# Pooling on one core: every second step's even product moves from VectorE to ScalarE and GpSimd

## The chip, the cores and the metric

One core of one Trainium2 chip runs the whole layer. The time is device microseconds (us) of one execution; a kernel is told by the median of its runs. The engines are TensorE (PE in the rows), VectorE (DVE), ScalarE (ACT), GpSimd (POOL) and SyncE (SP).

## The reference, cut to what matters

An input of 128 batches, 64 features and 750 times is pooled over windows of eight times, with a softmax inside each window; the 94 tokens of each batch then pass an attention layer and a small expert layer. The change is in the pooling alone:

```python
xp = x.reshape(B, F, nw, k).transpose(0, 2, 3, 1)          # k = 8, time padded to 752
scores = jnp.einsum('bwkf,of->bwko', xp, w) + b
weights = jax.nn.softmax(scores, axis=2)
pooled = jnp.sum(xp * weights, axis=2)                     # 94 tokens of 64 features
h = pooled
h = h + attn(layernorm(h), ...)                            # q, k, v rows; QR; three kinds of attention
h = h + ffn(layernorm(h), ...)                             # routed experts
```

## The kernel before

Two batches lie on the 128 partitions at a time (64 features each) and are called a pair; there are 64 pairs, in four groups of 16. `pool_project` (L288) does the pooling, the first layer norm and the q, k, v projection. It is written out by hand, one list of instructions for each engine, with semaphores between them, so each engine does its work strictly in the order of its own list.

Its unit is the step `i`, of 32, with an even and an odd pair. `x_g` holds two groups of pairs of 752 numbers for each partition, and the softmax weights of a group stand in `parts` as bf16 pieces. In a step:

- TensorE `spread` (L376) spreads the even pair's weights over the 64 features into banks 0 and 1 of `ps_spread` (four matmuls, L385), later the odd pair's into banks 2 and 3. Before it overwrites a bank it waits until the pair of the step before was taken from it. Behind a spread it computes some scores of the next group (L50), in the first ten of a group's sixteen spreads and not in the last group.
- The even pair: VectorE `product` (L577, L580) multiplies x by the weights straight from PSUM, in place, and `pooled(i, 0)` (L582, L584) sums each window of eight into `tokens`.
- The odd pair: ScalarE `odd_weights` (L488, L492) copies the weights from PSUM to `w_odd`, GpSimd (L549) multiplies x by them in place, and VectorE `pooled(i, 1)` sums, one step later.

Four pairs make a chunk, of 16; each is worked on in a later pair of steps. For chunk c, `centre` on TensorE is in step 2c+3 (odd), `squares` on ScalarE (L499, L500) in the same step, and in step 2c+4 (even): `variance` and `rows(c, 0)` on TensorE (L403, L414), `deviation` on ScalarE (a square root, L506), `inverse` on VectorE (L597), `rows_out(c, 0)` on VectorE (four instructions, L609), then, after VectorE's sums of the odd pair of the step before and the even pair of this step, `rows_out(c, 1)`. `grams` on TensorE (L426), `grams_out` on ScalarE and `gram_sum` on GpSimd (L536, L538, L540) are in step 2c+5 (odd). In an even step VectorE's list is therefore:

```python
                if i < STEPS:
                    product(i)
                c = chunk_at(i, 4)
                if c is not None:
                    inverse(c)
                    rows_out(c, 0)
                if 1 <= i <= STEPS:
                    pooled(i - 1, 1)
```

and behind that `pads`, `pooled(i, 0)` and `rows_out(c, 1)`. The softmax of the next group (`softmax`, `parted`) lies in the steps with `i % 8` of 4, 5 and 6: ScalarE and VectorE by turns, with an Exp on ScalarE (L482) at the end of step 4, a copy to bf16 ("hi", L455) at the end of step 5, and "mid" (L461, L463) in step 6; GpSimd does "rest" (L458) and "lo" (L466). The square root and the Exp need different tables on ScalarE, so a table load (ACT_TABLE_LOAD) stands ahead of the first of each after the other: ahead of L506 in steps 4, 6, 14 and 22.

Of the kernel before, what the change touches and what calls it, by code (L numbers as in the profile page):

```python
# [25 lines left out]
TP = N * WIN  # L26
# [261 lines left out]
def pool_project(nc, x, x_g, x_in, ps_score, tokens, gram, v_dram, qk_dram, top_dram, qk_rows, rows_in, k):  # L288
# [3 lines left out]
    STEPS = PAIRS // 2  # L292
    with ExitStack() as ctx:
        names = ("lo_zero scores_done scores_out maxima shifted exps sums_done inv_done weights_done hi_done rest_done "
                 "mid_done mid_moved lo_done spread_done even_done even_pooled odd_out odd_done odd_pooled "
                 "ready cent_done squared kept var_done std_done rstd_done tok_done gram_done gram_out gram_owned gram_halved gram_summed")
        s = {n: ctx.enter_context(sem("p_" + n)) for n in names.split()}
        stored = [ctx.enter_context(sem(f"stored{a}")) for a in range(2)]
# [11 lines left out]
        stat = sb("stat", [64, 3, N // 2])  # L310
        parts = sb("parts", [128, 2, 2, HALF], BF16)
        w_odd = sb("w_odd", [128, 2, TP])
        sq = sb("j_sq", [128, CP, NP])
        xc = sb("j_xc", [128, CP, NP])
        std = sb("j_std", [NP, 2 * CP])
# [11 lines left out]

        def halves(view):
            return view.rearrange("p (a t) -> p a t", a=2)

        def chunk_at(i, begun):

# [36 lines left out]
        @block.tensor  # L369
        def _(pe):  # L370
            def score(g, n):
                mm = score_pair(pe, x_g, x_in, ps_score, k, g % 2, n, g // 2)
                if n == GP - 1:
                    mm.then_inc(s["scores_done"], 1)

            def spread(g, n):  # L376
                if n == 0:
                    if g < NG - 1:
                        pe.wait_ge(s["scores_out"], g + 1)
                    pe.wait_ge(s["mid_moved"], g + 1)  # L380
                    pe.wait_ge(s["lo_done"], g + 1)
                pe.wait_ge(s["odd_out" if n % 2 else "even_done"], g * HP + n // 2)
                for half in range(2):
                    for part in range(2):
                        mm = pe.matmul(ps_spread[:, 2 * (n % 2) + half, 0:HALF], k["pair_sel"][:, half, n, :], parts[:, g % 2, part, :],  # L385
                                       start=(part == 0), stop=(part == 1))
                mm.then_inc(s["spread_done"], 1)
                if g < NG - 1:
                    for ahead in AHEAD[n]:
                        score(g + 1, ahead)  # L390

            def centre(c):
                pe.wait_ge(s["ready"], c + 1)
                if c:
                    pe.wait_ge(s["std_done"], c)
                    pe.wait_ge(s["gram_out"], c)
                pe.matmul(ps_c[:, 0:W], k["cent_w"][:], tokens[:, span(c, CP), :].rearrange("p r m -> p (r m)"),
                          start=True, stop=True).then_inc(s["cent_done"], 1)

            def variance(c):  # L400
                pe.wait_ge(s["kept"], c + 1)
                for r in range(CP):
                    mm = pe.matmul(ps_c[0:NP, W + 2 * r:W + 2 * r + 2], sq[:, r, :], k["mean_w"][:, 0:128:64], start=True, stop=True)  # L403
                mm.then_inc(s["var_done"], 1)

            def rows(c, h):
                if h:
                    pe.wait_ge(drained[0], c + 1)
                elif c:
                    pe.wait_ge(drained[1], c)  # L410
                for e in range(2):
                    for b in range(2):
                        own_rows = slice(64 * b, 64 * b + 64)
                        mm = pe.matmul(ps_tok[:, b, 192 * e:192 * e + 192], xc[own_rows, 2 * h + e, :],  # L414
                                       k["w_tok"][own_rows, b, :], start=True, stop=True)
                mm.then_inc(s["tok_done"], 1)

            def grams(c):
                for h in range(2):
                    pe.wait_ge(drained[h], c + 1)  # L420
                pe.wait_ge(s["std_done"], c + 1)
                for r in range(CP):
                    for b in range(2):
                        for j in range(4):
                            part = tok[0:N, c % 2, r, b, 32 * j:32 * j + 32]
                            mm = pe.matmul(ps_c[32 * j:32 * j + 32, 64 * r + 32 * b:64 * r + 32 * b + 32], part, part,  # L426
                                           start=True, stop=True)
                mm.then_inc(s["gram_done"], 1)

            pe.wait_ge(s["lo_zero"], 1)  # L430
            for i in range(STEPS + 4):
                if i < STEPS:
                    spread(i // HP, 2 * (i % HP))
                c = chunk_at(i, 4)
                if c is not None:
                    variance(c)
                    rows(c, 0)
                c = chunk_at(i, 5)
                if c is not None:
                    grams(c)  # L440
                if i < STEPS:
                    spread(i // HP, 2 * (i % HP) + 1)
                c = chunk_at(i, 4)
                if c is not None:
                    rows(c, 1)
                c = chunk_at(i, 3)
                if c is not None:
                    centre(c)
# [20 lines left out]
        def _(act):  # L469
            def softmax(g, part):  # L470
# [14 lines left out]
                if part == 3:  # L485
                    parted(act, g, "mid")

            def odd_weights(i):  # L488
                act.wait_ge(s["spread_done"], 2 * i + 2)
                if i >= 2:  # L490
                    act.wait_ge(s["odd_done"], i - 1)
                act.activation(halves(w_odd[:, i % 2, :]), ps_spread[:, 2:4, 0:HALF], ACT.Copy).then_inc(s["odd_out"], 1)  # L492
# [21 lines left out]
            for part in range(4):  # L514
                softmax(0, part)
            for i in range(STEPS + 4):
                c = chunk_at(i, 5)
                if c is not None:
                    grams_out(c)
                c = chunk_at(i, 4)  # L520
                if c is not None:
                    deviation(c)
                if i < STEPS:
                    odd_weights(i)
                c = chunk_at(i, 3)
                if c is not None:
                    squares(c)
                if i < STEPS - HP:
                    for part in {4: (0, 1), 5: (2,), 6: (3,)}.get(i % HP, ()):
                        softmax(i // HP + 1, part)  # L530

        @block.gpsimd
        def _(pool):
            def gram_sum(c):
                pool.wait_ge(s["gram_out"], c + 1)
                pool.tensor_tensor(own[:], own[:], k["mask4"][:].unsqueeze(1).unsqueeze(3).broadcast_to([128, 2 * CP, 4, D]), ALU.mult).then_inc(s["gram_owned"], 1)  # L536
                pool.wait_ge(s["gram_owned"], c + 1)
                pool.tensor_tensor(own[:, :, 0:2], own[:, :, 0:2], own[:, :, 2:4], ALU.add).then_inc(s["gram_halved"], 1)  # L538
                pool.wait_ge(s["gram_halved"], c + 1)
                pool.tensor_tensor(gram[:, span(c, 2 * CP), :], own[:, :, 0, :], own[:, :, 1, :], ALU.add).then_inc(s["gram_summed"], 1)  # L540

            pool.memset(parts[64:128, :, 1, :], 0.0).then_inc(s["lo_zero"], 1)
            parted(pool, 0, "rest")
            parted(pool, 0, "lo")
            for i in range(STEPS + 4):
                if i < STEPS:
                    odd = x_g[:, (i // HP) % 2, 2 * (i % HP) + 1, :]
                    pool.wait_ge(s["odd_out"], i + 1)
                    pool.tensor_tensor(odd, odd, w_odd[:, i % 2, :], ALU.mult).then_inc(s["odd_done"], 1)  # L549
                c = chunk_at(i, 5)  # L550
                if c is not None:
                    gram_sum(c)
                if i < STEPS - HP and i % HP == 5:
                    parted(pool, i // HP + 1, "rest")
                if i < STEPS - HP and i % HP == 6:
                    parted(pool, i // HP + 1, "lo")

        @block.vector
        def _(dve):
# [20 lines left out]
                dve.tensor_tensor(halves(even), halves(even), ps_spread[:, 0:2, 0:HALF], ALU.mult).then_inc(s["even_done"], 1)  # L580

            def pooled(i, odd):  # L582
                dve.wait_ge(s["odd_done" if odd else "even_done"], i + 1)
                dve.tensor_reduce(tokens[:, 2 * i + odd, 0:N], x_g[:, (i // HP) % 2, 2 * (i % HP) + odd, :].rearrange("p (w k) -> p w k", k=WIN),  # L584
                                  AX.X, ALU.add).then_inc(s["odd_pooled" if odd else "even_pooled"], 1)

# [27 lines left out]
            softmax(0, 0)  # L614
            softmax(0, 1)
            for i in range(STEPS + 4):
                if i < STEPS:
                    product(i)
                c = chunk_at(i, 4)
                if c is not None:  # L620
# [921 lines left out]
```

## Time and profile before

| | |
|---|---|
| median of 3 runs | 875.92 us (872.6 to 876.63) |
| the profiled execution | 875.29 us, of which the span of the trace is 873.4 us |
| busy over the span | PE 88%, PEld 65%, DVE 81%, ACT 52%, POOL 59% |
| granted TensorE clock over the span | 0.941 of full |
| first and last even product (L580) start at | 36.8 and 202.3 us |
| sixteen `inverse` (L597) start from, to | 51.6 and 217.4 us |

Times are us from the start of the span. In a row of a timeline the first number is the start, the second the duration, and the bracket at the end says how long the engine had been idle before it and who ended that. Busy shares are of the window named; a busy PE is not PE at its peak, since matmul ends are modelled.

### The profile page before, as it was taken

The numbers are of one execution on the slowest core, as the hardware profiler recorded it, in microseconds if no ns is written. First come the engines' busy times: TensorE is split into PE (matmuls) and PEld (weight loads), VectorE is DVE, ScalarE is ACT, GpSimd is POOL, SyncE is SP. The second block draws the span as 40 slices with busy tenths as digits, with TensorE's granted clock in tenths as the row PEclk, the third lists the DMA queues.
The fourth block names the chain that finished last, engine by engine and source line by source line (L and its number), as shares of the span: only waits on it lengthen the run. The fifth ranks groups of instructions, "written<-read, shape, count | busy, mean of one in ns | idle before, by whom it ended". The sixth has DMA issues, their size and how long they took to land.

```text
span 873.4 us, 39834 instructions
## 1 busy us (share of the span) xinstructions
PE 765.1 (88%) x16837; PEld 566.1 (65%) x16837; DVE 709.7 (81%) x1376; ACT 452.7 (52%) x943; POOL 515.0 (59%) x580
## 2 busy tenths in 40 slices
PE   3478898776695799999999999999999999799994
PEld 2245454444575577777777787777777877466663
DVE  4387878775598499999999999999999999767762
ACT  2362434322344365555565566655656556477773
POOL 3244444443000688888888888888888887222220
PEclk9798879878698699999999999999999999999998
DMA  8756662662580222222222222222222221011111
GB/s 291 294 170 199 201 193 65 131 129 59 156 146 2 63 65 67 65 71 67 73 64 65 65 64 64 64 66 66 73 73 65 64 64 45 1 24 30 28 29 33
DMA packets 89198, 77.63 MB, mean 89 GB/s; under 512 B 37145, under 2 KB 79708, under 8 KB 89052
## 3 DMA queue, kind: packets, MB, share of 16 engines
q1 hardware_dynamic: 88524, 73.83, 29.4%
q8 instruction: 131, 2.15, 1.0%
q10 hardware_dynamic: 528, 1.54, 0.5%
q14 instruction: 15, 0.12, 0.0%
HBM read 59.23 MB, written 13.04 MB: 83 GB/s over the span
## 4 chain that ended last, share of the span: by engine, by line
PE 50%; DVE 11%; issue 3%; ACT 1%; POOL 0%; POOLq 0%; ACTq 0%; DVEq 0%
PE ps_dot L1091 10%; PE ps_m L1115 8%; PE ps_a L1141 7%; PE ps_a L1133 7%; PE ps_a L1227 4%; DVE row_max_o L1351 3%; DVE row_max_e L1353 3%; PE ps_a L1104 3%; DVE row_max L1339 2%; DVE sums L1371 2%; PE ps_m L1077 2%; PE ps_a L1212 2%; PE ps_dot L1184 1%; PE ps_a L1235 1%; PE ps_m L1121 1%
## 5 line engine op out<-in xcount | busy, mean ns | idle before, releaser
L1270 ACT ACTIVATE sq<-ps_dot 128x376 f32<-128x376 f32 x384 | 165.2, 482 | 152.3 <-PE ps_dot L1091 144.3
L1091 PE MATMUL ps_dot<-q_st,k_blk 64*64 64x94 f32 x6144 | 170.5, 249 | 1.1 <-ACT sq L1270 0.8
L1091 PEld LDWEIGHTS ps_dot<-q_st,k_blk 64*64 64x64 f32 x6144 | 134.6, 134 | 53.0 <-issue 28.9
L1028 POOL TENSOR_TENSOR half<-prob 128x564 f32<-128x564 f32 x64 | 75.6, 1182 | 61.3 <-ACT prob L1265 61.3
L1013 POOL TENSOR_TENSOR v_blk<-v_rep,vmask 128x384 f32<-128x384 f32 x128 | 106.8, 856 | 7.1 <-PE ps_m L1121 5.2
L549 POOL TENSOR_TENSOR x_g<-x_g,w_odd 128x752 f32<-128x752 f32 x32 | 57.0, 1780 | 89.4 <-ACT w_odd L492 89.4
L1035 POOL TENSOR_TENSOR k_blk<-k_cm,hmask 128x768 f32<-128x768 f32 x64 | 96.8, 1513 | 1.8 <-PE ps_a L1133 1.8
L1037 POOL TENSOR_TENSOR k_mix<-k_cm,cols 128x768 f32<-128x768 f32 x64 | 96.9, 1514 | 0.0
L1339 DVE TENSOR_REDUCE row_max<-ps_a 128x94 f32<-128x564 f32 x128 | 89.4, 740 | 5.9 <-PE ps_a L1141 5.7
L1141 PE MATMUL ps_a<-sq,mix_w 64*32 64x282 f32 x2048 | 82.4, 406 | 0.3 <-ACT sq L1270 0.3
L1115 PE MATMUL ps_m<-prob,v_blk 128*64 128x94 f32 x1536 | 76.6, 248 | 1.1 <-ACT prob L1265 1.1
L1262 ACT ACTIVATE prob<-prob,head_const 128x564 f32<-128x564 f32 x64 | 49.1, 767 | 51.6 <-DVE prob L1361 51.6
L1133 PE MATMUL ps_a<-q_st,k_mix 64*64 64x94 f32 x3072 | 75.4, 243 | 0.5 <-DVE prob L1361 0.3
L1064 POOL COPY w_sel<-ffn_w 128x258 f32 x64 | 25.9, 404 | 77.9 <-DVE qk_rows L1427 52.3
L1115 PEld LDWEIGHTS ps_m<-prob,v_blk 128*64 128x64 f32 x1536 | 64.8, 136 | 8.7 <-ACT prob L1265 1.7
L385 PE MATMUL ps_spread<-parts,pair_sel 128*128 128x376 bf16 x256 | 60.4, 365 | 10.0 <-POOL parts L466 10.0
L1133 PEld LDWEIGHTS ps_a<-q_st,k_mix 64*64 64x64 f32 x3072 | 68.0, 134 | 1.1 <-issue 1.0
L1346 DVE TENSOR_TENSOR k_blk<-ps_m,hmask 128x768 f32<-128x768 f32 x64 | 61.3, 957 | 7.5 <-PE ps_dot L1091 4.9
L1371 DVE TENSOR_REDUCE sums<-half 128x94 f32<-128x282 f32 x128 | 60.0, 470 | 1.7 <-POOL half L1028 1.7
L1021 POOL TENSOR_TENSOR m_blk<-m_t,mask 128x128 f32<-128x128 f32 x64 | 26.0, 407 | 57.2 <-POOLq L678 57.2
L584 DVE TENSOR_REDUCE tokens<-x_g 128x94 f32<-128x752 f32 x64 | 57.9, 924 | 0.5 <-POOL x_g L549 0.5
L1141 PEld LDWEIGHTS ps_a<-sq,mix_w 64*32 64x32 f32 x2048 | 47.6, 106 | 9.1 <-ACT sq L1270 0.7
(221 smaller groups left out, 1440.2 us busy)
## 6 DMA issues: line engine op xcount, KB each, us to landing
v_rep<-v_rows SPq DMA_DIRECT2D x128, 192.0 KB, 3.1
x_g<-in_x_dram SPq DMA_DIRECT2D x15, 1500.0 KB, 7.8
qk_rows_kept<-tok SPq DMA_DIRECT2D x16, 384.0 KB
qk_rows<-qk_rows_kept SPq DMA_DIRECT2D x4, 1536.0 KB, 11.2
v_rows<-tok SPq DMA_DIRECT2D x16, 192.0 KB
q_st<-q_cm SPq DMA_DIRECT2D x64, 47.0 KB, 1.9
out_dram<-rows SPq DMA_DIRECT2D x16, 188.0 KB
x_g<-in_x_dram ACTq DMA_DIRECT2D x1, 1500.0 KB, 7.3
```

Source lines behind the costliest of these rows:

```text
L1013: vb = pool.tensor_tensor(v_blk[:, a, b].rearrange("p t (o d) -> p (t o) d", o=H), v_rep[:, a, b].rearrange("p (t o d) -> p (t o) d", o=H, ...
L1028: pool.tensor_tensor(half[:], prob[:, a, :, 0:3, :], prob[:, a, :, 3:6, :], ALU.add).then_inc(s["half_done"], 1)
L1035: pool.tensor_tensor(k_blk[:, a, :, 0], k_cm[:, span(i, 1), :].rearrange("p i (u m) -> p (i u) m", m=4).unsqueeze(2).broadcast_to([128, NT ...
L1037: pool.tensor_tensor(k_mix[:, a].rearrange("p t x o -> p (t x) o"), k_cm[:, span(i, 1), :].rearrange("p i m -> p (i m)").unsqueeze(2).broa ...
L1091: mm = pe.matmul(ps_dot[64 * v:64 * v + 64, (2 * g + b) % 3, N * c:N * c + N], k_blk[rows, a, SLOTS * (3 * v + g) + c].rearrange("p k h m ...
L1115: pe.matmul(ps_m[64 * b:64 * b + 64, AV_AT:AV_AT + N], v_blk[:, a, b, t, :], prob[:, a, b, t, :], start=(t == 0), stop=(t == NT - 1), skip ...
L1133: mm = pe.matmul(ps_a[half_of, BANK[b][t // 3], N * (t % 3):N * (t % 3) + N], k_mix[64 * b:64 * b + 64, a, t, 8 * w:8 * w + 8].rearrange(" ...
L1141: mm = pe.matmul(ps_a[32 * c:32 * c + 32, BANK[b][v], 0:3 * N], k["mix_w"][64 * v:64 * v + 64, :], sq[64 * v:64 * v + 64, b, c].rearrange( ...
L1270: act.activation(sq[:, b, :, g, :], ps_dot[:, (2 * g + b) % 3, 0:SLOTS * N].rearrange("p (c n) -> p c n", c=SLOTS), ACT.Square).then_inc(s ...
L1339: dve.tensor_reduce(top[:, b, :], bass.AP(ps_a[:].tensor, 1024 * b, [[4 * 512, 128], [1, N], [512, 2], [N, 3]]), AX.XY, ALU.max).then_inc( ...
L1346: dve.tensor_tensor(k_blk[:, a, :, 1], ps_m[:, KT_AT:KT_AT + NP].rearrange("p (u m) -> p u m", m=4).unsqueeze(2).broadcast_to([128, NT * S ...
L1371: dve.tensor_reduce(sums[:, b], half[:, b].rearrange("p t n -> p n t"), AX.X, ALU.add).then_inc(s["sums_done"], 1)
```

## The change

In every even step from step 2 on (15 steps: 2, 4, ..., 30) the even pair goes the way of the odd one: ScalarE copies its weights to a new buffer `w_even` (one, not two), GpSimd multiplies, and VectorE only sums. Steps 0 and all odd steps stay as they were. The counts in the waits are kept by `count_of`, since two semaphores now tell of the even pairs.

```diff
+        w_even = sb("w_even", [128, TP])
...
+        def moved(i):
+            return i % 2 == 0 and i >= 2
+
+        def count_of(i, on_pool):
+            return sum(1 for n in range(i + 1) if moved(n) == on_pool)
...
-                pe.wait_ge(s["odd_out" if n % 2 else "even_done"], g * HP + n // 2)
+                i = g * HP + n // 2
+                if n % 2:
+                    pe.wait_ge(s["odd_out"], i)
+                elif i:
+                    pe.wait_ge(s["even_out" if moved(i - 1) else "even_done"], count_of(i - 1, moved(i - 1)))
...
+            def even_weights(i):
+                act.wait_ge(s["spread_done"], 2 * i + 1)
+                if count_of(i, True) > 1:
+                    act.wait_ge(s["even_moved"], count_of(i, True) - 1)
+                act.activation(halves(w_even[:]), ps_spread[:, 0:2, 0:HALF], ACT.Copy).then_inc(s["even_out"], 1)
...
             for i in range(STEPS + 4):
+                if i < STEPS and moved(i):
+                    even_weights(i)
                 c = chunk_at(i, 5)
                 if c is not None:
                     grams_out(c)
...
                 if i < STEPS:
+                    if moved(i):
+                        even = x_g[:, (i // HP) % 2, 2 * (i % HP), :]
+                        pool.wait_ge(s["even_out"], count_of(i, True))
+                        pool.tensor_tensor(even, even, w_even[:], ALU.mult).then_inc(s["even_moved"], 1)
                     odd = x_g[:, (i // HP) % 2, 2 * (i % HP) + 1, :]
...
-                dve.wait_ge(s["odd_done" if odd else "even_done"], i + 1)
+                if odd:
+                    dve.wait_ge(s["odd_done"], i + 1)
+                else:
+                    dve.wait_ge(s["even_moved" if moved(i) else "even_done"], count_of(i, moved(i)))
...
-                if i < STEPS:
+                if i < STEPS and not moved(i):
                     product(i)
```

ScalarE's list around step 6, before (L455 is the softmax's "hi", L506 the square root of chunk 1, L492 the odd pair's weights, L461 and L463 "mid"):

```order
L500 ACTIVATE j_xc<-ps_c 128x384
L455 ACTIVATE parts<-soft 64x376
L506 ACT_TABLE_LOAD
L506 ACTIVATE j_std<-ps_c,ln_eps 96x8
L492 ACTIVATE w_odd<-ps_spread 128x752
L461 ACTIVATE mid<-rest 64x376
L463 ACTIVATE parts<-mid 64x376
```

and with the change (L466, L503, L523, L509, L472 and L474 are "hi", the new copy, the square root, the odd pair's weights and "mid"):

```order
L517 ACTIVATE j_xc<-ps_c 128x384
L466 ACTIVATE parts<-soft 64x376
L503 ACTIVATE w_even<-ps_spread 128x752
L523 ACT_TABLE_LOAD
L523 ACTIVATE j_std<-ps_c,ln_eps 96x8
L509 ACTIVATE w_odd<-ps_spread 128x752
L472 ACTIVATE mid<-rest 64x376
```

The new copy stands ahead of the table load and the square root. VectorE's list in the even step 10, before (L580 is the product, L597 the inverse, L609 `rows_out`, L584 a sum, L590 `pads`):

```order
L580 TENSOR_TENSOR x_g<-x_g,ps_spread 128x752 [waits p_spread_done]
L597 RECIPROCAL j_rstd<-j_std 96x8 [waits drained1,drained0,p_std_done]
L609 SCALAR_TENSOR_TENSOR tok<-ps_tok,j_rstd,bias_row 96x192 [waits p_gram_done,p_tok_done,stored1,p_rstd_done]
L609 SCALAR_TENSOR_TENSOR tok<-ps_tok,j_rstd,bias_row 96x192 x3
L584 TENSOR_REDUCE tokens<-x_g 128x94 [waits p_odd_done]
L590 TENSOR_REDUCE tokens<-tokens 128x4x2 [waits p_even_pooled,p_odd_pooled]
L584 TENSOR_REDUCE tokens<-x_g 128x94 [waits p_even_done]
L609 SCALAR_TENSOR_TENSOR tok<-ps_tok,j_rstd,bias_row 96x192 [waits p_gram_done,p_tok_done,stored1,p_rstd_done]
```

and with the change (L623, L635, L610, L616 in the same order):

```order
L623 RECIPROCAL j_rstd<-j_std 96x8 [waits drained1,drained0,p_std_done]
L635 SCALAR_TENSOR_TENSOR tok<-ps_tok,j_rstd,bias_row 96x192 [waits p_gram_done,p_tok_done,stored1,p_rstd_done]
L635 SCALAR_TENSOR_TENSOR tok<-ps_tok,j_rstd,bias_row 96x192 x3
L610 TENSOR_REDUCE tokens<-x_g 128x94 [waits p_odd_done]
L616 TENSOR_REDUCE tokens<-tokens 128x4x2 [waits p_even_pooled,p_odd_pooled]
L610 TENSOR_REDUCE tokens<-x_g 128x94 [waits p_even_moved]
L635 SCALAR_TENSOR_TENSOR tok<-ps_tok,j_rstd,bias_row 96x192 [waits p_gram_done,p_tok_done,stored1,p_rstd_done]
```

The product is gone, and the sum of the even pair waits for GpSimd. GpSimd's list from step 9 to step 11 with the change (L555, L557, L559 are `gram_sum`; L569 is the new multiply, L572 the odd one):

```order
L555 TENSOR_TENSOR own<-own,mask 128x256
L557 TENSOR_TENSOR own<-own 128x8x16
L559 TENSOR_TENSOR gram<-own 128x64
L569 TENSOR_TENSOR x_g<-x_g,w_even 128x752
L572 TENSOR_TENSOR x_g<-x_g,w_odd 128x752 x2
```

The new multiply stands behind the grams of the step before and ahead of the odd multiply of its own step; without it the two rows around it followed one another.

## Rows read from the trace of the kernel before

**Rows 1.** Windows, three rounds of two steps: us, busy (instructions), clock, DMA

```profile
87.27:97.88 10.61, 9.40 (x156) 5.33 (x155) 8.20 (x16) 3.12 (x6) 4.91 (x5) 1.00 0.68 207
...
166.01:175.66 9.65, 6.89 (x108) 4.19 (x107) 8.20 (x16) 3.02 (x6) 4.88 (x6) 1.00 0.96 182
175.66:188.12 12.46, 10.03 (x107) 6.15 (x106) 8.20 (x16) 3.11 (x6) 5.54 (x7) 0.66 0.56 122
```

**Rows 2.** Waits from 35 to 210: in total, times, longest

```profile
PE ps_spread L385 <- POOL parts L466: 10.0, 1, 10.0
...
DVE j_rstd L597 <- ACT j_std L506: 13.6, 15, 1.9
```

**Rows 3.** Timeline of VectorE, step 12

```profile
95.40 0.94 DVE L580 TENSOR_TENSOR x_g<-x_g,ps_spread 128x752 f32<-128x752 f32 x1 [1.03 <-PE ps_spread L385]
97.24 0.20 DVE L597 RECIPROCAL j_rstd<-j_std 96x8 f32<-96x8 f32 x1 [0.91 <-ACT j_std L506]
97.88 1.39 DVE L609 SCALAR_TENSOR_TENSOR tok<-ps_tok,j_rstd,bias_row 96x192 f32<-96x192 f32 x4 [0.44 <-PE ps_tok L414]
...
100.22 0.93 DVE L584 TENSOR_REDUCE tokens<-x_g 128x94 f32<-128x752 f32 x1
```

**Rows 4.** Timeline of ScalarE, steps 11 and 12

```profile
94.77 0.49 ACT L499 ACTIVATE j_sq<-ps_c 128x384 f32<-128x384 f32 x1 [0.50 <-PE ps_c L397]
95.15 0.49 ACT L500 ACTIVATE j_xc<-ps_c 128x384 f32<-128x384 f32 x1
96.95 0.26 ACT L506 ACTIVATE j_std<-ps_c,ln_eps 96x8 f32<-96x8 f32 x1 [1.31 <-PE ps_c L403]
98.51 0.80 ACT L492 ACTIVATE w_odd<-ps_spread 128x752 f32<-128x752 f32 x1 [1.30 <-PE ps_spread L385]
```

**Rows 5.** Timeline of GpSimd, steps 11 and 12

```profile
97.31 0.32 POOL L540 TENSOR_TENSOR gram<-own 128x64 f32<-128x64 f32 x1
99.39 1.78 POOL L549 TENSOR_TENSOR x_g<-x_g,w_odd 128x752 f32<-128x752 f32 x1 [1.76 <-ACT w_odd L492]
```

**Rows 6.** Timeline of ScalarE, step 6

```profile
62.84 1.28 ACT L506 ACT_TABLE_LOAD   x1
64.13 0.26 ACT L506 ACTIVATE j_std<-ps_c,ln_eps 96x8 f32<-96x8 f32 x1
```

**Rows 7.** Timeline of VectorE, step 6

```profile
64.43 0.20 DVE L597 RECIPROCAL j_rstd<-j_std 96x8 f32<-96x8 f32 x1 [1.31 <-ACT j_std L506]
64.66 1.39 DVE L609 SCALAR_TENSOR_TENSOR tok<-ps_tok,j_rstd,bias_row 96x192 f32<-96x192 f32 x4
```

**Rows 8.** Timeline of step 4: ScalarE, then VectorE

```profile
49.99 1.28 ACT L506 ACT_TABLE_LOAD   x1
51.28 0.26 ACT L506 ACTIVATE j_std<-ps_c,ln_eps 96x8 f32<-96x8 f32 x1
...
52.20 1.39 DVE L609 SCALAR_TENSOR_TENSOR tok<-ps_tok,j_rstd,bias_row 96x192 f32<-96x192 f32 x4 [0.42 <-PE ps_tok L414]
```

**Rows 9.** Timeline of steps 24 and 30: GpSimd, then VectorE

```profile
166.37 0.32 POOL L540 TENSOR_TENSOR gram<-own 128x64 f32<-128x64 f32 x1
...
198.17 0.32 POOL L540 TENSOR_TENSOR gram<-own 128x64 f32<-128x64 f32 x1
...
166.01 1.39 DVE L609 SCALAR_TENSOR_TENSOR tok<-ps_tok,j_rstd,bias_row 96x192 f32<-96x192 f32 x4 [0.44 <-PE ps_tok L414]
...
168.36 0.92 DVE L584 TENSOR_REDUCE tokens<-x_g 128x94 f32<-128x752 f32 x1
...
200.11 0.93 DVE L584 TENSOR_REDUCE tokens<-x_g 128x94 f32<-128x752 f32 x1
```

**Rows 10.** Line L575 by itself: durations in ns, minimum/median/maximum, first and last start

```profile
L575 DVE TENSOR_TENSOR soft<-soft,stat x4: 543/970/979, 31.5 to 152.0; 64x376 f32<-64x376 f32 x4
```

**Rows 11.** Timeline of steps 15 and 16: GpSimd, then VectorE

```profile
121.34 0.32 POOL L540 TENSOR_TENSOR gram<-own 128x64 f32<-128x64 f32 x1
...
123.71 0.93 DVE L584 TENSOR_REDUCE tokens<-x_g 128x94 f32<-128x752 f32 x1
```

More of the change, by code:

```diff
@@ L294, in pool_project @@
         names = ("lo_zero scores_done scores_out maxima shifted exps sums_done inv_done weights_done hi_done rest_done "
-                 "mid_done mid_moved lo_done spread_done even_done even_pooled odd_out odd_done odd_pooled "
+                 "mid_done mid_moved lo_done spread_done even_done even_out even_moved even_pooled odd_out odd_done odd_pooled "
                  "ready cent_done squared kept var_done std_done rstd_done tok_done gram_done gram_out gram_owned gram_halved gram_summed")
```

## The prediction

> **What bounds the kernel now.** I read the windows by round first, then the waits of the pooling stage, then the timelines of the engines in three kinds of round. A round is two steps, from one `rows_out(c, 0)` (L609) to the next, and works off one chunk. A plain round takes 10.61 us while VectorE works 8.20 of it, and without scores 9.65 us with the same 8.20 [rows 1]. So VectorE is the busiest, but not full. Where is its idle time? In the waits, `inverse` (L597) was held up by ScalarE's square root (L506) 15 times, 13.6 us in all [rows 2], and a sixteenth lies after that window. It has 16 instances, so VectorE has come to it early each time. In step 12 the product (L580) starts at 95.40, as soon as the spread is there, and ends at 96.34; VectorE is then idle for 0.91 us until the root, and 0.44 us more until TensorE's rows [rows 3]. The product stands between two idle times.
>
> The loop that sets the time of a round is this: `rows_out(c, 0)`, the odd sum, `pads`, the even sum, `rows_out(c, 1)` on VectorE, without a gap, 97.88 to past 101 [rows 3]; then on TensorE the grams, which wait for the second `rows_out`, the odd spread, `centre`, the next even spread, the variance and the rows; then the next `rows_out(c, 0)`. In the softmax rounds its last link is another: ScalarE's table load and square root.
>
> **What the change removes.** 15 products of 0.94 us [rows 3], 14.1 us of VectorE. They free nothing on the loop: after each comes a wait for the root. Nor does TensorE gain: the only engine a spread waited for in the stage is GpSimd's `parts`, 10.0 us, once, at the start [rows 2], never a product. Worth: 0.
>
> **What it adds on ScalarE.** 15 copies of 0.80 us, the row of `odd_weights` [rows 4], same shape and banks. In a plain round the copy comes after `xc` (95.15 + 0.49 = 95.64), the spread is done by then (the product started at 95.40), and the root waits for TensorE until 96.95 [rows 4]. The copy is through at about 96.4: it fits, with 0.5 us to spare. TensorE's next even spread now waits for that copy, not for a product ending at 96.34, and needs it some 4 us later. Its cover is the 1.31 us of idle before the root; where that is gone, the copy costs its length. It is gone in the four steps where a table load stands between the copy and the root, as the order shows for step 6. There the root starts when its load ends (62.84 + 1.28 = 64.12, and 64.13), the inverse 0.30 later, `rows_out` 0.23 after that, with no wait for TensorE [rows 6, 7]. A copy ahead of the load moves all of it. Its price lies between its full 0.80 and about 0.70, since two such instructions in a row overlap by 0.11 (the second starts 0.38 after the first, which is 0.49 long) [rows 4]; I take 0.70, because here the copy follows another instruction directly. Steps 6, 14 and 22: **3 x 0.70 = 2.1 us**. In step 4 the root follows its load in the same way (51.28), but `rows_out` waited until 52.20 for TensorE [rows 8]. With the copy it could start at 51.28 + 0.70 + 0.30 + 0.23 = 52.51: **0.3 us**.
>
> **What it adds on GpSimd.** 15 multiplies of 1.78 us [rows 5]. Queued behind each is the odd multiply of the same step; waiting for it is the even sum, and behind that, on VectorE, `rows_out(c, 1)`, which is on the loop. In step 12 the grams end at 97.63 [rows 5]; the weights are there before that; the new multiply runs to about 99.41, and the sum starts at 100.22 [rows 3]: 0.8 us to spare. The odd multiply of the step started at 99.39 [rows 5] and now starts within 0.1 us of that; its sum comes in the next step, over 2 us after its end. So the plain rounds with scores are covered, most barely in step 16, where the grams end at 121.66, the multiply at 123.44, and the sum starts at 123.71 [rows 11]: 0.27 left. In the last group TensorE has no scores and the round is 0.96 us shorter [rows 1], while GpSimd's work is not. In step 24 the multiply ends at 166.69 + 1.78 = 168.47 where the sum started at 168.36, in step 30 at 198.49 + 1.78 = 200.27 against 200.11 [rows 9]. With step 26, the same to 0.03 us, three sums are late by 0.11 to 0.16: **0.4 us**. In step 28 TensorE is slow and covers it. In steps 2 and 3 sums come later by under 1 us, ahead of an idle time on VectorE; 0. SyncE's loads wait for sums of a whole quarter and are needed a group later; 0. "rest" and "lo" on GpSimd are at most moved with the softmax rounds; 0.
>
> **Does the new GpSimd work slow VectorE?** The third softmax pass (L575) takes 543 ns once and 970 at the median [rows 10]; it reads two tensors of SBUF, and the long ones are those with GpSimd at work beside them. But L609, with one operand in PSUM, took 1.39 us at 166.01 with the gram sum (166.37 to 166.69) inside it, as at 97.88 [rows 3, 9], and a window sum beside a multiply took 0.93 [rows 3, 5]. The multiplies will lie beside `rows_out` and the sums, not L575. Price 0. The Trainium skill says in "SBUF — State Buffer", section "SBUF: two separate sides", that VectorE and GpSimd share a port pair as an exclusive lock, for VectorE instructions with two SBUF inputs or in a two-port mode. By that rule the sum is the same; L575 agrees with it. If instead every VectorE instruction were shut out, it would be the third rival.
>
> **The sum.** 2.1 + 0.3 + 0.4 = **+2.8 us** on the profiled 875.29, which is 0.63 below the median of the runs. I put it on the median: 875.92 + 2.8 = **878.7 us**. The bounds of the terms are small: 3 x 0.80 for the softmax steps, 0.4 for step 4 and 0.8 for lateness give +3.6; if the load steps cost 0.5 each and nothing is late, +1.6. About half a per cent (4.4 us) is what a measurement can tell from no change, so this is a forecast of no change, from the slow side.
>
> **The rivals.**
> - *GpSimd becomes the late one (slower).* If copy, hand-over and multiply take together 1 us more than I have them, the even sum is late by 1.1 in steps 24, 26 and 30, by 0.7 in step 16, by 0.2 in steps 12 and 20: 4.5 us where I have 0.4, so +6.9, 882.8 us. It decides, that is, it brings more than half a per cent, from about 0.5 us on. For it: the spare times are 0.3 to 1.1 us. Against: 1.78 us is the same shape on the same engine, and the hand-over from ScalarE was 0.08 us (98.51 + 0.80, then 99.39) [rows 4, 5].
> - *VectorE was the bound after all (faster).* It has the largest share of a round in the last group, 8.20 of 9.65 [rows 1]. If each product removed shortened its round: 15 x 0.94 = 14.1 less, plus the 2.8, about 864.6 us. Against: the wait for the root behind every product [rows 2].
> - *Every VectorE instruction is shut out while GpSimd multiplies (slower).* `rows_out(c, 0)` at 97.88 would wait until 99.41, 1.5 us; in some twelve rounds by about 1.2 on the mean: 14 more, 893 us. Against: L609 at 166.01.
> - *The clock falls elsewhere.* The same round without scores took 9.65 us at a granted clock of 1.00 and 12.46 at 0.66 [rows 1], that is 2.8 us. Full speed is 2.4 GHz, and in the long round the clock fell to 1.2 for a part. Its falls come after stretches in which TensorE waited, above all for the softmax, and the change makes three of these 0.7 longer. One such round more: 881.5; one less: 875.9.
> - That the change does not do what it says is ruled out by the order: the 15 products are gone, the copies and multiplies there.
>
> **How the numbers follow.** Forecast as summed 0.60; GpSimd late 0.12; one slow round more 0.14; one less 0.09; VectorE the bound 0.03; shut out 0.02. The range takes in the clock cases and most of the late GpSimd: 875.0 to 883.5 us, which leaves out the last two, the far end of GpSimd late, and some scatter (the runs before span 4 us). Slower by over 0.5% (above 880.3): GpSimd late, shut out and most of the slow round, 0.27. Faster by over 0.5%: 0.04 with scatter. Within: 0.69.
>
> **What the profile after would show.** VectorE's busy time down by 14 us, ScalarE's up by 12, GpSimd's up by 26.7. If I am right, the idle time of the inverse before the root grows by about 0.9 in each plain round and the rounds keep 10.61 and 9.65 (+0.1); the rounds that end in steps 6, 14 and 22 take 0.7 more than 12.46 (from 52.20 to 64.66 [rows 7, 8]); waits of the even sum for the new multiply are under 0.2 us. GpSimd late would show as waits of 0.5 us and more before the even sum; VectorE the bound as plain rounds of 9.7 us; shut out as L609 above 1.39. I am wrong if the whole moves by over 0.5% with the clock of the rounds as before.

## The result, and the profile after

| | before | changed |
|---|---|---|
| median of 20 runs | 875.47 us (870.83 to 880.6) | 878.81 us (875.22 to 883.79) |
| the profiled execution, its span | 875.29, 873.4 us | 883.62, 881.7 us |
| DVE, ACT, POOL busy over the span | 709.7, 452.7, 515.0 us | 696.1, 463.5, 540.4 us |

The ratio of the changed kernel to the one before is 1.0043, with a 95% interval of 1.0025 to 1.0062: slower by 3.8 us (2.2 to 5.4). The forecast was 878.7 us, put on the median of three runs, 875.92. Over twenty the median of the kernel before is 875.47, so that the two medians lie 3.3 us apart, and that the forecast is within 0.1 us of the measured median is luck in part. VectorE did lose 13.6 us of work and GpSimd took on 25.4; the time did not follow either.

The profiled execution of the changed kernel is one of its slowest, 8.3 us above that of before by the span. I divided this at the starts of `rows_out(c, 0)`, sixteen in each trace. The first spread comes later by 1.5 us, before any changed instruction. The first `rows_out` (step 4) is at 54.02, not 52.20: 0.3 more. The fifteen rounds from there take 168.86 us, not 166.55: 2.3 more. What follows the last takes 4.2 more (658.8, not 654.7), and its code is the same; this is the scatter that the runs show too. The changed stage accounts for 0.3 + 2.3 = 2.6 us.

The waits of the changed kernel from 35 to 215 us (engine line waited for: us in total, times, longest):

```profile
DVE j_rstd L623 <- ACT j_std L523: 42.8, 15, 3.5
...
PE ps_spread L396 <- POOL parts L477: 9.9, 1, 9.9
...
DVE x_g L603 <- PE ps_spread L396: 6.8, 2, 4.6
...
DVE tokens L610 <- POOL x_g L569: 0.6, 1, 0.6
```

The first row answers to 13.6 us of before [rows 2], so there are 29 us more of waiting for the square root. Half of that is only a new name: with the product gone, VectorE's wait for the spread, which stood ahead of it, runs on into the wait for the root. Before, the product's own waits were these (35 to 210 us):

```profile
DVE x_g L580 <- PE ps_spread L385: 20.9, 13, 4.7
```

The two waits together were 20.9 + 13.6 = 34.5 us and are now 6.8 + 42.8 = 49.6: 15 us more, for about 14 us of products that are gone. The last row above is the only wait for the new multiply that the view shows, in step 2.

A plain round and a softmax round. First the timelines of ScalarE and VectorE in steps 11 and 12 (start, duration, what, and in brackets the idle time before):

```profile
97.15 0.49 ACT L517 ACTIVATE j_xc<-ps_c 128x384 f32<-128x384 f32 x1
97.52 0.81 ACT L503 ACTIVATE w_even<-ps_spread 128x752 f32<-128x752 f32 x1
98.95 0.26 ACT L523 ACTIVATE j_std<-ps_c,ln_eps 96x8 f32<-96x8 f32 x1 [0.62 <-PE ps_c L414]
...
99.24 0.20 DVE L623 RECIPROCAL j_rstd<-j_std 96x8 f32<-96x8 f32 x1 [2.88 <-ACT j_std L523]
99.88 1.39 DVE L635 SCALAR_TENSOR_TENSOR tok<-ps_tok,j_rstd,bias_row 96x192 f32<-96x192 f32 x4 [0.44 <-PE ps_tok L425]
```

The copy (L503) lies in the idle time before the root, of which 0.62 us of 1.31 [rows 4] are left. Then ScalarE in step 6 and VectorE behind it:

```profile
64.12 0.52 ACT L466 ACTIVATE parts<-soft 64x376 bf16<-64x376 f32 x1 [1.61 <-DVE soft L598]
64.54 0.77 ACT L503 ACTIVATE w_even<-ps_spread 128x752 f32<-128x752 f32 x1
65.33 1.28 ACT L523 ACT_TABLE_LOAD   x1
66.62 0.26 ACT L523 ACTIVATE j_std<-ps_c,ln_eps 96x8 f32<-96x8 f32 x1
...
66.92 0.20 DVE L623 RECIPROCAL j_rstd<-j_std 96x8 f32<-96x8 f32 x1 [2.84 <-ACT j_std L523]
67.15 1.39 DVE L635 SCALAR_TENSOR_TENSOR tok<-ps_tok,j_rstd,bias_row 96x192 f32<-96x192 f32 x4
```

Here the copy pushes the table load back, by the 0.67 us that it adds between "hi" and the load, and everything behind it follows. The round from step 4 to step 6 takes 67.15 - 54.02 = 13.13 us; before it was 12.46 [rows 7, 8].

### The profile page after: what moved, and what is told of

The parts are those of the page before. It is cut to its first block, busy times and chain, and to the rows that moved or that the text cites. A ratio compares the mean times of both kernels' runs of the same rounds, so it can differ in the third digit from the quotient of the medians.

```text
span 881.7 us, 39863 instructions
## 1 busy us (share of the span) xinstructions
PE 771.1 (87%) x16837; PEld 568.8 (65%) x16837; DVE 696.1 (79%) x1361; ACT 463.5 (53%) x958; POOL 540.4 (61%) x595
## 4 chain that ended last, share of the span: by engine, by line
PE 51%; DVE 10%; issue 3%; ACT 1%; POOL 0%; POOLq 0%; ACTq 0%; DVEq 0%
PE ps_dot L1117 10%; PE ps_m L1141 8%; PE ps_a L1167 7%; PE ps_a L1159 7%; PE ps_a L1253 4%; DVE row_max_o L1377 3%; DVE row_max_e L1379 3%; PE ps_a L1130 3%; DVE row_max L1365 2%; PE ps_m L1103 2%; PE ps_a L1238 2%; PE ps_dot L1210 2%; DVE sums L1397 2%; PE ps_a L1261 1%; PE ps_dot L1220 1%
## 5 line engine op out<-in xcount | busy, mean ns | idle before, releaser
L572 POOL TENSOR_TENSOR x_g<-x_g,w_odd 128x752 f32<-128x752 f32 x32 | 57.0, 1781 | 65.1 <-ACT w_odd L509 65.1
L1372 DVE TENSOR_TENSOR k_blk<-ps_m,hmask 128x768 f32<-128x768 f32 x64 | 61.3, 958 | 7.5 <-PE ps_dot L1117 4.9
L610 DVE TENSOR_REDUCE tokens<-x_g 128x94 f32<-128x752 f32 x64 | 57.9, 925 | 2.0 <-POOL x_g L572 1.3
```

Source lines behind the costliest of these rows:

```text
L1372: dve.tensor_tensor(k_blk[:, a, :, 1], ps_m[:, KT_AT:KT_AT + NP].rearrange("p (u m) -> p u m", m=4).unsqueeze(2).broadcast_to([128, NT * S ...
```

## The experiments

Rounds are read as above, from one first `rows_out` to the next, in the one profiled execution of each kernel. "Softmax" are the three that end in steps 6, 14 and 22, "plain" those with scores from step 10 to 12 and from 18 to 20, "last group" one without scores; the last two where the granted clock is 1.00. (The round before each of these plain ones, also at 1.00, takes 0.3 us more: 10.93 in the kernel before.) "Lock" is the median time of one instruction, the third softmax pass on VectorE, and is explained at e5. The ratio is to the kernel before as it ran beside that kernel; twenty runs of the changed kernel, six of e4 and of the first r3, twelve of the others.

| kernel | softmax | plain | last group | lock, ns | ratio to before (95%) |
|---|---|---|---|---|---|
| before | 12.46, 12.45, 12.46 | 10.61 | 9.65 | 970 | |
| changed | 13.13, 13.13, 13.13 | 10.61 | 9.64 | 971 | 1.0043 (1.0025 to 1.0062) |
| e1, copies only | 13.18, 13.18, 13.20 | 10.61 | 9.64 | 968 | 1.0011 (0.9988 to 1.0035) |
| e2, copies off the load | 12.46, 12.64, 12.46 | 10.61 | 9.80 | 976 | 1.0022 (0.9998 to 1.0047) |
| e3, products left out | 12.60, 12.46, 12.45 | 10.61 | 9.64 | 972 | 0.9984 (0.9960 to 1.0008) |
| e4, a second multiply | 13.14, 13.13, 13.14 | 10.61 | none | 973 | 1.0128 (1.0091 to 1.0165) |
| e5, both moved | 12.02, 12.64, 12.03 | 10.61 | 9.65 | 543 | 1.0013 (0.9989 to 1.0037) |
| r1, before, sum first | 11.74, 11.76, 11.77 | 9.92 | 9.50 | 975 | 0.9950 (0.9928 to 0.9972) |
| r2, e2 and sum first | 12.07, 11.77, 11.77 | 9.92 | 9.8 | 976 | 0.9974 (0.9947 to 1.0002) |
| r3, e5 and sum first | 11.62, 11.33, 11.34 | 9.92 | 9.50 | 542 | 0.9916 (0.9885 to 0.9947) |
| r3 once more, beside r4 | 11.64, 11.33, 11.33 | 9.92 | 9.50 | 542 | 0.9940 (0.9917 to 0.9963) |
| r4, r1 and grams late | 11.31, 11.33, 11.34 | 9.92 | none | 542 | 0.9966 (0.9943 to 0.9988) |

**e1.** To the kernel before, ScalarE's copies alone:

```diff
+                act.activation(w_even[:], w_odd[:, (i - 1) % 2, :], ACT.Copy).then_inc(s["even_out"], 1)
...
+                if i < STEPS and moved(i):
+                    even_weights(i)
```

> The kernel before with ScalarE's 15 extra copies alone, in the same places of ScalarE's list (they read the odd weights of the step before, so VectorE keeps its products and the result is the reference's). My theory (the copies cost where they stand ahead of a table load, and nearly nothing else costs): the softmax rounds that end in steps 6, 14 and 22 take 13.1 us, not 12.46; step 4's rows come 0.3 later; plain rounds stay at 10.61 and 9.65; +2.4 us in all, about 878. The rival that GpSimd's multiplies cost: no change, 875.5.

The softmax rounds went to 13.18 to 13.20, the plain and last ones stayed. So the copies alone make the softmax rounds longer, with neither GpSimd's multiplies nor a missing product. (These copies read SBUF and take 0.83 us, those of the changed kernel 0.81.) The median, 874.81 us against 874.36, is below the 878 expected: the three rounds make 2.2 us, 0.25%, and the interval of this run, -0.1% to +0.35%, holds that but shows no difference by itself.

**e2.** To the changed kernel, the copies of four steps in other places of ScalarE's list:

```diff
-                if i < STEPS and moved(i):
+                if i < STEPS and moved(i) and i != 4 and not (i % HP == 6 and i < STEPS - HP):
                     even_weights(i)
...
                     deviation(c)
+                if i == 4:
+                    even_weights(i)
...
+                    if i % HP == 5:
+                        even_weights(i + 1)
                     for part in {4: (0, 1), 5: (2,), 6: (3,)}.get(i % HP, ()):
```

> The changed kernel with the four copies of steps 4, 6, 14 and 22 moved: in step 4 behind the square root, in the others ahead of the bf16 copy of the softmax, into ScalarE's 1.6 us of idle there. My theory: softmax rounds back to 12.46, 0.3 to 0.5 us over the kernel before, about 876.0. The rival that GpSimd's multiplies cost: as the changed kernel, 878.8.

Two softmax rounds are back at 12.46. The third, 12.64, fell in part in a stretch at 1.2 GHz (granted clock 0.75 over the round), as it did in the kernel before, where it took 12.45. The spread ended at 106.27, the copy in front of "hi" started at 106.31, and "hi" could start only at 107.00: the new place is free at full clock and costs 0.2 us here. The time, 876.5 against 874.36 (+1.9, interval -0.2 to +4.1), is no sharper than e1's. But its trace shows the other cost where the profile of the changed kernel had hidden it. Windows of two rounds of the last group at full clock:

```profile
164.73:174.53 9.80, 6.88 (x108) 4.17 (x107) 7.36 (x15) 3.71 (x7) 6.60 (x7) 1.00 0.91 178
174.53:184.32 9.79, 6.88 (x108) 4.18 (x107) 7.36 (x15) 3.71 (x7) 6.59 (x7) 1.00 0.39 92
```

They take 9.80 where the kernel before takes 9.65 [rows 1]: the even sum is late by 0.15 in each, the amount that I had worked out. A third sum, that of step 28, is late by as much, in a round of 12.62 at a clock of 0.66.

**e3.** To the kernel before, 15 products left out; the even sum waits for the spread, and TensorE no longer waits for these products:

```diff
-                if i < STEPS:
+                if i < STEPS and not moved(i):
                     product(i)
```

> The kernel before with the 15 products of the even steps left out and nothing in their place (the even pairs of these steps are summed without their weights). My theory: the products stand between two idle times of VectorE, so no change, 875.5 within 1 us, and the idle time before the inverse grows by about 0.9 a round. The rival that VectorE bounds the pooling: 14 us less, 861.

873.78 against 874.36, ratio 0.9984 with 1 in its interval. Step 12 of it on VectorE:

```profile
97.72 0.20 DVE L611 RECIPROCAL j_rstd<-j_std 96x8 f32<-96x8 f32 x1 [2.88 <-ACT j_std L515]
98.35 1.39 DVE L623 SCALAR_TENSOR_TENSOR tok<-ps_tok,j_rstd,bias_row 96x192 f32<-96x192 f32 x4 [0.44 <-PE ps_tok L423]
```

The idle time of before, 1.03 and 0.91 around a product of 0.94 [rows 3], became one of 2.88. VectorE, busy for 8.20 us of each round, gave up 14 us in all and the rounds stayed the same; only the first softmax round differs, 12.60 against 12.46, with its third pass at 1114 ns and part of it at the lower clock. This settles the faster rival.

**e4.** To the changed kernel, one more multiply on GpSimd in front of each even one:

```diff
+                        pool.tensor_tensor(scrap[:], w_even[:, 0:HALF], w_even[:, 0:HALF], ALU.mult)
                         pool.tensor_tensor(even, even, w_even[:], ALU.mult).then_inc(s["even_moved"], 1)
```

> The changed kernel with one more multiply on GpSimd ahead of each of the 15 (376 numbers a partition, about 0.9 us, into a buffer that nobody reads; the result is the reference's). My theory: it costs where the even sum has less than 0.86 us to spare after the multiply, which by the trace of the changed kernel is 0.04 in steps 16 and 26, 0.4 to 0.5 in 8, 24, 28 and 30, 0.8 in 12 and 20: together +3.5 us (2.5 to 4.5), about 882.3. If GpSimd were hidden with room, 878.8; if it were late everywhere, 15 x 0.86 = 12.9 more, 891.7.

885.88 us against 874.36, ratio 1.0128: 11.2 us (8.0 to 14.4) over the kernel before, some 7 over the changed one, twice what I expected. The even sums waited for the multiply (L571) 3.8 us in 6 waits:

```profile
DVE tokens L612 <- POOL x_g L571: 3.8, 6, 1.4
```

Of these 1.4 us are in step 2, where the changed kernel waits too (0.6) and next to nothing follows: the first `rows_out` comes 17.30 us behind the first spread, against 17.16. On the loop are 2.4 us in five waits, 0.84 in steps 16 and 24 and 0.2 to 0.3 in 8, 26 and 28; I had expected 3.5. The fifteen rounds took 176.29 us, not 168.86 as in the changed kernel: 7.4 more, some three times the waits. Plain rounds at full clock and without a late sum kept 10.61, the softmax rounds 13.13 and 13.14, so the extra multiply costs nothing by itself. What the waits leave open goes with TensorE's clock. Its timeline around the late sum of step 16, in this kernel and then in the changed one:

```profile
124.06 0.81 PE L397 MATMUL ps_spread<-parts,pair_sel 128*128 128x376 bf16 x4
124.80 0.53 PE L50 MATMUL ps_score<-x_g,score_w 128*32 128x188 f32 x8
127.39 0.75 PE L438 MATMUL ps_c<-tok 94*32 94x32 f32 x64 [2.06 <-issue]
128.07 1.43 PE L397 MATMUL ps_spread<-parts,pair_sel 128*128 128x376 bf16 x4
129.43 1.48 PE L50 MATMUL ps_score<-x_g,score_w 128*32 128x188 f32 x16
```

```profile
125.74 0.81 PE L396 MATMUL ps_spread<-parts,pair_sel 128*128 128x376 bf16 x4
126.48 0.53 PE L50 MATMUL ps_score<-x_g,score_w 128*32 128x188 f32 x8
128.30 0.75 PE L437 MATMUL ps_c<-tok 94*32 94x32 f32 x64 [1.30 <-issue]
128.99 0.81 PE L396 MATMUL ps_spread<-parts,pair_sel 128*128 128x376 bf16 x4
129.73 0.84 PE L50 MATMUL ps_score<-x_g,score_w 128*32 128x188 f32 x16
```

Idle for 2.06 us before the grams, TensorE ran the spread behind them in 1.43 us, at a granted clock of 0.51; idle for 1.30, in 0.81, at 1.00. The round took 13.43 us at a granted clock of 0.87, and 11.10 at 1.00. A sum that was late by 0.8 cost 2.3. In the last group no round of e4 was left at full clock (11.4 to 12.0 us, clock 0.72 to 0.85), the one from step 30, without a late sum, included. The length of one idle time does not decide it alone: in the kernel before, TensorE was idle for 1.59 us before the grams both at 170.68, and ran the next spread in 0.81, and at 180.33, and ran it in 1.44. That the late sums brought the falls of e4 is therefore likely, since no other kernel here has a slow round from step 16 and only one other (r4) has four in the last group, but it rests on one trace.

**e5.** To e2, the grams behind the even multiply of the next step, on GpSimd:

```diff
+                c = chunk_at(i, 6)
+                if c is not None:
+                    gram_sum(c)
...
-                c = chunk_at(i, 5)
-                if c is not None:
-                    gram_sum(c)
```

> The changed kernel with the four copies moved as in the run before and with GpSimd's three gram instructions put behind the even multiply of the next step, so that this multiply comes about 1.5 us sooner. My theory: both costs of the change are gone, every round as in the kernel before (12.46, 10.61 and 9.65 where the clock is full), no even sum waits for its multiply, and the time is that of the kernel before within 0.2%. The rival that something else in the change costs (GpSimd beside VectorE, a hand-over): 2 to 3 us more than before remain.

The last group is back at 9.65 and the only wait for the even multiply is in step 2 (0.6 us), so by the rounds nothing else of the change costs. The runs say it less sharply: ratio 1.0013 with 1 inside, but up to 3.2 us more would fit as well. Two softmax rounds are shorter than ever before, 12.02 and 12.03 (the middle one, again in part at 1.2 GHz, takes 12.64 as in e2), which I had not expected. Their third pass here, minimum/median/maximum in ns:

```profile
L603 DVE TENSOR_TENSOR soft<-soft,stat x4: 541/543/543, 33.2 to 152.8; 64x376 f32<-64x376 f32 x4
```

In the kernel before the pass took 543/970/979 [rows 10]. It reads two SBUF tensors; it used to meet the gram instructions on GpSimd (there, in step 5, the pass started at 61.3 and the first of them at 61.25), and with those moved it takes 0.43 us less, which these two rounds get in full. So this exclusion between the two engines was on the path of the kernel before.

**r1 to r4.** The loop of the prediction says what would help: the odd sum and the pads stand on it, though VectorE could do them in its idle time before the inverse. r1 is the kernel before, with VectorE's even step in another order:

```diff
+                if 1 <= i <= STEPS:
+                    pooled(i - 1, 1)
+                c = chunk_at(i, 2)
+                if c is not None:
+                    pads(c)
                 c = chunk_at(i, 4)
                 if c is not None:
                     inverse(c)
                     rows_out(c, 0)
-                if 1 <= i <= STEPS:
-                    pooled(i - 1, 1)
-                c = chunk_at(i, 2)
-                if c is not None:
-                    pads(c)
```

> The kernel before with VectorE's order in an even step changed: the odd sum of the step before and the pads stand ahead of the inverse, in VectorE's idle time, not behind the first rows_out. By the loop as I read it, the even sum and the second rows_out come sooner, the latter until TensorE's rows are there: 0.7 us less in each of 14 rounds, plain rounds 9.9 and 9.0 us, about 865 to 867. If TensorE, not this loop, set the rounds: no change.

870.68 against 874.09: 4.4 us faster (2.4 to 6.3), half of what I expected. VectorE's step 12 in it:

```profile
93.91 0.94 DVE L580 TENSOR_TENSOR x_g<-x_g,ps_spread 128x752 f32<-128x752 f32 x1 [1.03 <-PE ps_spread L385]
94.77 0.93 DVE L584 TENSOR_REDUCE tokens<-x_g 128x94 f32<-128x752 f32 x1
95.73 0.16 DVE L590 TENSOR_REDUCE tokens<-tokens 128x8 f32<-128x8 f32 x1
95.84 0.20 DVE L597 RECIPROCAL j_rstd<-j_std 96x8 f32<-96x8 f32 x1
96.39 1.39 DVE L609 SCALAR_TENSOR_TENSOR tok<-ps_tok,j_rstd,bias_row 96x192 f32<-96x192 f32 x4 [0.35 <-PE ps_tok L414]
97.70 0.92 DVE L584 TENSOR_REDUCE tokens<-x_g 128x94 f32<-128x752 f32 x1
98.87 1.39 DVE L609 SCALAR_TENSOR_TENSOR tok<-ps_tok,j_rstd,bias_row 96x192 f32<-96x192 f32 x4 [0.25 <-PE ps_tok L414]
```

The second `rows_out` follows the first by 2.48 us, not 3.2, and waits for TensorE. The plain rounds take 9.92 as forecast, but the last group 9.50 at the best, not 9.0, and two of its four rounds 10.23 and 10.46 at clocks of 0.83 and 0.84. The trace shows where the half microsecond went. VectorE in step 28 of r1:

```profile
178.94 0.94 DVE L580 TENSOR_TENSOR x_g<-x_g,ps_spread 128x752 f32<-128x752 f32 x1 [0.45 <-PE ps_spread L385]
180.28 0.94 DVE L584 TENSOR_REDUCE tokens<-x_g 128x94 f32<-128x752 f32 x1 [0.40 <-POOL x_g L549]
181.25 0.16 DVE L590 TENSOR_REDUCE tokens<-tokens 128x8 f32<-128x8 f32 x1
181.36 0.20 DVE L597 RECIPROCAL j_rstd<-j_std 96x8 f32<-96x8 f32 x1
181.59 1.39 DVE L609 SCALAR_TENSOR_TENSOR tok<-ps_tok,j_rstd,bias_row 96x192 f32<-96x192 f32 x4
```

In this shorter round the odd sum has to wait for GpSimd's odd multiply, and now the inverse and `rows_out` stand behind it. TensorE's rows started at 180.00; in the kernel before `rows_out` starts 1.04 us behind them (174.62, then 175.66), here 1.59. The difference, 0.55, is what is missing to 9.0.

r2 is e2 with the same order, r3 is e5 with it, r4 is r1 with the grams one step later on GpSimd. What I expected of them, in this order, and of r3 run once more beside r4:

> The same new order of the sums in the changed kernel with its four copies moved. The even sum now comes 1.04 us sooner, so its multiply on GpSimd is late in most rounds: 0.2 in the plain ones, 0.6 to 1.0 where it had less than 0.5 to spare, and each late round may cost the clock as well. Less is gained than in the kernel before with this order: about 868 to 871.

> As the last, with the gram instructions behind the even multiply. The multiply is in time again, so the rounds are those of the kernel before with the new order of sums, 9.9 and 9.0, about 865 to 867; where VectorE's missing product (0.94 us of it in each round) is worth something at last, up to 3 us less than that. If it is worth nothing: equal to it.

> The kernel before (even products on VectorE) with the two orders that gained: the odd sum ahead of the inverse, and the gram instructions one step later on GpSimd. If the moved products are worth nothing even here, the rounds are those of the run r3: softmax 11.33, plain 9.92, last group 9.50, about 868. If VectorE's missing 0.94 us is what gained in r3, the softmax rounds stay at 11.76 and it is 1 to 2 us slower. The third softmax pass should take 0.54 us in all four groups, since no gram sum runs beside it.

> The run r3 once more on the same chip as the one above, for the comparison: 868, rounds of 11.33, 9.92 and 9.50.

r2 took 873.72 against 874.09 (ratio 0.9974, with 1 just inside its interval, 0.9947 to 1.0002): its even sums waited for the multiply 9 times, 4.5 us in all. It lies between the kernel before and r1, as I had it, but its gain is less than I gave it and is not clear of noise. r3 is the fastest kernel of the study, 868.27 against 874.09, ratio 0.9916; run again beside r4 it took 869.77 against 874.05, ratio 0.9940 (0.9917 to 0.9963), and r4, the same without the change under study, 871.91, 0.9966 (0.9943 to 0.9988), where I had expected 868 as well. Softmax and plain rounds of the two agree (11.3, 9.92), so in these rounds what I had left open for VectorE's missing product is not there. They differ in the last group: three rounds of 9.50 at full clock (and one of 10.45 at 0.84) in r3, both times, and in r4 all four of 10.23 to 10.25, each at 0.83:

```profile
171.71:181.94 10.23, 8.23 (x107) 4.74 (x106) 8.33 (x16) 3.02 (x6) 4.89 (x6) 0.83 0.43 102
```

In r1, with the same work on VectorE, two of the four rounds in this place had full clock (9.50) and two 0.83 and 0.84 (10.23, 10.46). So whether the moved products keep the clock up, or the profiled runs happened to fall on that side, stays open. The times point to a small gain: r4's twelve runs lie 2.1 us above the twelve of r3 beside them, with an interval of about 0.5 to 3.8 for the difference of the means. If it holds, the change that costs 3.8 us in the kernel as it was is worth some 2 with its four copies moved and both orders right; no run here shows by what path.

## Why the prediction was right

- *Products worth 0.* Shown by e3: 14 us of VectorE's work left out, no change in any kind of round. Two readings around it were off, and the sum uses neither. "VectorE is the busiest" holds only without scores: in the plain round [rows 1] has TensorE at 9.40 us and VectorE at 8.20. And the idle time before the inverse grew by 1.97 us (0.91 to 2.88), not by 0.9, since the idle time ahead of the product joined it.
- *Copies free in plain rounds, 0.7 in the softmax ones, 2.1 in all.* Measured: plain 10.61 and 10.61; softmax 0.67, 0.68 and 0.67 more, 2.0 in all. The copy was taken at 0.70 from the overlap of two instructions in a row, and the load did move by 0.67. e1 shows that the copy alone does it, e2 that its place in front of the table load does. Step 4: 0.3 forecast, 0.3 found (54.02 - 52.20, less the 1.5 of the late start).
- *Late even sums, 0.4 in steps 24, 26 and 30.* The size of one was right, the places were not all. Against the odd sum in front of it the even sum comes 0.15 us later in steps 16 and 26 of the profiled run, and not in 24 and 30, where it has 0.47 and 0.38 us to spare: the rounds before those ran in part at the low clock (0.69 and 0.85 granted), at which TensorE's spread takes 1.43 us and not 0.81, while GpSimd's multiply keeps its 1.76 to 1.80. Of the two only step 16 shows in the time, 11.10 for 10.93; the round from 26 took 10.98 at a clock of 0.84. In e2 the sums of 24, 26 and 28 are late, and the two rounds at full clock have it: 9.80. Step 16 had 0.27 to spare by my reading [rows 11] and lost it because the round before took 10.46 us, more of it at full clock, and not 11.04. In these places it is the clock of the round before that decides which sums are late; that there are two or three of them, of 0.15, holds.
- *No slowing of VectorE by the multiplies.* L635 has 402/404/415 ns in the changed kernel, with a multiply beside it in most rounds, and the new multiply 1762/1776/1800. In the kernel before L609 had 401/404/415. The third softmax pass, with two SBUF tensors, did take longer beside the gram sum (e5). The Trainium skill's "SBUF — State Buffer", section "SBUF: two separate sides", has VectorE and GpSimd shut each other out for VectorE instructions with two SBUF inputs; these rows agree with it on both counts. I had called that lock worth nothing here; it is worth nothing to the change, but 0.43 us a softmax round in both kernels.
- *The clock as scatter.* The three longer softmax rounds brought no slow round more in the profiled runs: seven of fifteen have a granted clock under 0.95 before and after. The clock gave back 1.5 us in the round from step 26 (12.46, then 10.98) and took it in the next (9.65, then 11.10); over the slow rounds together, the softmax one aside, the difference is 0.1 us. Other executions may differ.
- *The slower rival, GpSimd late.* It did not happen. Its price was mis-sized, as e4 shows: I had lateness cost its own length; in e4 2.4 us of it went with 7.4 us in the rounds.

The sum, +2.8, stands beside 2.6 in the profile's changed stage (2.0 for the softmax rounds, 0.3 for step 4, 0.2 for step 16, 0.1 of clock) and 3.8 (2.2 to 5.4) in the runs. The largest term, 2.0, is shown by e1 and e2 in the rounds; in the times neither is clear of noise. ScalarE's busy time rose by 10.8 us and GpSimd's by 25.4, a little less than the 12 and 26.7 of the forecast.

## What to carry to other kernels

An engine that is busy for 77 to 85% of a round can give up work for nothing: look at whether an idle time follows the work, before paying for its removal with two other engines. When an instruction is added to an in-order list, its price is that of the places where the cover is missing; here 4 of 15 copies carried nearly all of what the profile shows (2.3 of 2.6 us), and another place in the list, a few rows earlier or later, was free or nearly so. And the loop that was written down to show why the change gains nothing also showed the order of sums that gained about as much as the change cost, 4.4 us. Before an instruction is moved forward in such a list, ask what it waits for: the odd sum took its wait for GpSimd along and lost half a microsecond a round in the last group.

## What the runs showed that I had not expected

- A wait on TensorE's path can cost more than itself: in e4, with 2.06 us of idle before the grams, the next matmuls ran at 1.2 GHz (1.43 us for four), in the changed kernel, with 1.30 us, at 2.4 GHz (0.81); the round with the sum 0.8 us late took 13.43 us, not 11.10.
- The pass with two SBUF operands took 541 to 543 ns with the gram sum out of its way and 970 beside it, and the order of two things on GpSimd decided it.
- Two copies of ScalarE in a row start 0.4 us apart while each is 0.5 to 0.8 us long; a table load starts only when the copy before it has ended (64.54 + 0.77, then 65.33).
